# A unit's bank read right behind its round, the second norm one period later, the last round at place 36

### What does this kernel compute?

```
x = x + banded_attention(layernorm(x))            # the "units": two sequences each
x = x + cross_attention(layernorm(x), ctx, mask)  # 16 sequences, one per period
x = x + experts(layernorm(x))
```

### Which lines change?

Round 7 moves from place 44.3 to 36.2. VectorE's pieces that read a round's bank (`band`, `add`, `lo`, `c`, `set`) stand 0.1 behind the round. The second norm's pieces (`stat2`, `aggr2`, `nrm2`, and GpSimd's power for it) and `const` move from places 42.9 to 58.9 of the even period to places 1.9 to 20.9 of the odd one. The store of x1 and the load of the next x come later in the queue that issues DMAs.

```diff
-UNIT_AT = (11.5, 14.5, 16.5, 23.5, 36.2, 11.5, 14.5, 44.3)
+UNIT_AT = (11.5, 14.5, 16.5, 23.5, 36.2, 11.5, 14.5, 36.2)
...
-UNIT_STAGES = ((0, 1.9, "stat1"), (0, 3.9, "aggr1"), (0, 7.9, "nrm1"), (2, 17.3, "band"), (2, 18.9, "max"),
-               (2, 22.1, "recip"), (4, 36.9, "add"), (4, 42.9, "stat2"), (4, 46.9, "aggr2"), (4, 54.3, "nrm2"),
-               (4, 58.9, "const"), (5, 12.2, "lo"), (6, 15.2, "c"), (7, 45.0, "set"))
+UNIT_STAGES = ((0, 1.9, "stat1"), (0, 3.9, "aggr1"), (0, 7.9, "nrm1"), (2, 16.6, "band"), (2, 18.9, "max"),
+               (2, 22.1, "recip"), (4, 36.3, "add"), (5, 1.9, "stat2"), (5, 3.9, "aggr2"), (5, 7.9, "nrm2"),
+               (5, 11.6, "lo"), (6, 14.6, "c"), (5, 20.9, "const"), (7, 36.3, "set"))
...
-        elif kind == "unit" and j in (0, 4):
-            out.append((n + (-6.3 if j == 0 else 12.3), "unit", 0, j))
+        elif kind == "unit" and j in (0, 5):
+            out.append((n - 6.3, "unit", 0, j))
...
-                        if t == 0 and turned_over is not None:
-                            store_x1(sp, w, turned_over, x1_dram)
-                        if t == 4 and turned_over is not None and turned_over + 1 < NU2:
-                            load_x(sp, w, turned_over + 1, x)
                         if t == 5 and turned_over is not None:
                             store_n2(sp, w, turned_over, n2hi_dram, n2lo_dram)
                         if t == 6 and turned_over is not None:
                             turn_c(sp, w, turned_over, c_dram)
+                            store_x1(sp, w, turned_over, x1_dram)
...
+                        if t == 9 and turned_over is not None and turned_over + 1 < NU2:
+                            load_x(sp, w, turned_over + 1, x)
...
-                                unit_gpsimd(pool, w, unit_of(b, j), j // 4)
+                                unit_gpsimd(pool, w, unit_of(b, j), j // 5)
```

### Where does the old version spend its time?

One profiled execution on the slowest core, in us unless ns is written; L12 is line 12 of the kernel. 1 busy time (PEld: TensorE's weight loads), 2 busy tenths in 40 slices (PEclk: granted clock), 3 DMA queues, 4 the chain that ended last, 5 costly groups with the idle time before them and its releaser, 6 DMA issues. The chain is left out here.

```text
span 1583.9 us, 30091 instructions
## 1 busy us (share of the span) xinstructions
PE 1460.1 (92%) x10586; PEld 1406.2 (89%) x10586; DVE 1130.9 (71%) x2764; ACT 881.6 (56%) x1663; POOL 991.3 (63%) x1125
## 2 busy tenths in 40 slices
PE   7779999999999999999999999999999999966696
PEld 6669999999999999999999999999999999965585
DVE  1358777877787777777786868687868686759465
ACT  1145565565656565656565656565656565626353
POOL 1267575767576767676676757675757675525564
PEclk9589999999999999999999999999999999977898
DMA  3111111111111111211111111111111101024322
GB/s 81 49 36 54 40 57 36 55 48 53 38 52 48 53 34 41 60 41 52 32 61 43 55 36 55 39 52 33 51 39 53 33 32 34 10 75 130 90 62 90
DMA packets 99935, 80.46 MB, mean 51 GB/s; under 512 B 16882, under 2 KB 98603, under 8 KB 99787
## 3 DMA queue, kind: packets, MB, share of 16 engines
q1 hardware_dynamic: 97178, 74.16, 15.9%
q0 software_dynamic: 2112, 4.29, 0.8%
q10 hardware_dynamic: 496, 0.10, 0.0%
HBM read 67.37 MB, written 11.15 MB: 50 GB/s over the span
## 5 line engine op out<-in xcount | busy, mean ns | idle before, releaser
L1033 ACT CAST pT_hi<-banks 128x512 fp32r<-128x512 f32 (+1 forms) x672 | 363.2, 544 | 321.3 <-PE banks L1212 316.1
L1107 DVE TENSOR_TENSOR pT_lo<-banks,pT_hi 128x512 fp32r<-128x512 f32 (+1 forms) x576 | 359.4, 627 | 236.6 <-ACT pT_hi L1033 230.6
L964 POOL TENSOR_SCALAR probs<-probs,row_inv 128x1408 f32<-128x1408 f32 x192 | 278.8, 1452 | 235.3 <-DVE row_inv L1099 235.0
L942 POOL TENSOR_SCALAR bias<-mask,c_all 128x1444 f32<-128x1444 uint8 (+1 forms) x208 | 307.1, 1476 | 118.8 <-DVE nmax L1092 108.9
L1212 PE MATMUL banks<-ident,probs 128*128 128x128 f32 (+1 forms) x2304 | 364.8, 274 | 10.2 <-POOL probs_half L966 4.8
L1236 PE MATMUL banks<-pT_hi,ctx_hi 128*128 128x256 f32 (+1 forms) x1056 | 327.6, 310 | 2.6 <-DVE ctxT_lo L1133 2.6
L1024 ACT ACTIVATE probs<-probs,nmax 128x1448 f32<-128x1448 f32 x192 | 289.9, 1510 | 56.3 <-DVE nmax L1092 55.8
L1236 PE MATMUL banks<-pT_lo,ctx_hi 128*128 128x256 f32 (+1 forms) x1056 | 302.0, 286 | 0.0
L1236 PE MATMUL banks<-pT_hi,ctx_lo 128*128 128x256 f32 (+1 forms) x1056 | 301.8, 286 | 0.0
L1212 PEld LDWEIGHTS banks<-ident,probs 128*128 128x128 f32 (+1 forms) x2304 | 270.0, 140 | 23.5 <-DVE pT_lo L1107 12.0
L1196 PE MATMUL banks<-ctxT_hi,qh 128*128 128x362 f32 x832 | 241.1, 371 | 10.1 <-POOL ql L1001 9.9
(11 more groups left out here) (284 smaller groups left out, 2352.0 us busy)
## 6 DMA issues: line engine op xcount, KB each, us to landing
mask<-in_mask_BxSxS_bk SPq DMA_DIRECT2D x192, 180.5 KB
nat<-in_ctx SPq DMA_DIRECT2D x16, 704.0 KB
up_raw<-in_L_ffn_W SPq DMA_DIRECT2D x32, 128.0 KB, 2.2
xs_dram<-empty SPq DMA_DIRECT2D x20, 130.0 KB, 1.7
rows<-xs_dram SPq DMA_DIRECT2D x10, 260.0 KB, 2.9
down_raw<-in_L_ffn_W SPq DMA_DIRECT2D x16, 128.0 KB, 2.4
t_both<-yk_dram SPq DMA_DIRECT2D x3, 512.0 KB, 4.8
mask<-in_mask_BxSxS_bk SPq DMA_DIRECT2D x16, 90.2 KB
```

Of the source, the lines that this page charges most:

```text
L942: pool.tensor_scalar(bias[(t + i) % 2][0:n, 0:SK], masks[m % MSLOTS][0:n, :], MASKED, c_all[0:n, bb, t:t + 1], ALU.mult, ALU.add).then_inc ...
L964: pool.tensor_scalar(prob(j)[0:n, 0:FIRST], prob(j)[0:n, 0:FIRST], rinv[0:n, s:s + 1], 1.0, ALU.mult, ALU.mult)
L1033: act.copy(pT_hi[tslot(i, j)][:, 0:width], banks[:, T_BANK + j % 2, 0:width]).then_inc(turned_hi, 1)
L1107: dve.tensor_tensor(p_lo, turn, p_hi.bitcast(F32), ALU.subtract).then_inc(turned_lo, 1)
```

### How long did it take before?

| | before |
|---|---|
| time, median of 3 (lowest to highest) | 1580.31 us (1580.31 to 1582.99) |
| the profiled execution's own time | 1585.67 us |
| its span | 1583.9 us |
| TensorE matmul busy | 1460.1 us (92%) |
| VectorE busy | 1130.9 us (71%) |
| GpSimd busy | 991.3 us (63%) |
| ScalarE busy | 881.6 us (56%) |
| DMA engines, mean over the span | 51 GB/s |
| mean granted TensorE clock | 0.963 |

### Did it help?

The edit saved 0.51% of the run time.

The changed kernel takes 1573.58 us (median of 5 runs, 1573.0 to 1574.19) against 1580.67 us (1580.31 to 1584.12) for the kernel before on the same chip. The ratio is 0.9949 with an interval of 0.9935 to 0.9964: faster by 0.5%, or 8 us by the ratio and 7 us by the medians.

The account below looks back on a forecast made before the run. TensorE was taken to bound the stretch between 150 and 1350 us, so only its few waits counted. The terms 4.5 + 2.7 + 7 - 5 gave about 9 us off 1580.3: 1571 us, range 1565 to 1580.

Parts of the forecast that it names:

- The addition ahead of one difference: Behind round 4, in each of seven later units: one difference fewer stands before the addition, 0.65 us each, 4.5 us gained.
- Round 7 at the place of round 4: Round 7 leaves a place with 5.2 us of waits in seven units; 2.5 us given back for a copy, 2.7 us net.
- The second norm into the next period: Its pieces leave the crowded query-preparation stretch, 7 us gained, and enter a stretch with little TensorE idling, 5 us lost.
- The strongest way to the other side: Moved norm pieces cost 2.69 us a unit in their new stretch, 19 against 14 us gained: 1585 us; slower by over 0.2%: 0.12.
- The stores and loads that moved with the norm: They have ten places or more to spare in their new positions, so nothing was expected of them.

### Why was the prediction right, and where its steps were wrong?

The forecast was 1571 us, 9 us faster; 1573.6 us came, 7 to 8 us faster. The direction and the size of the sum held. One of its three terms held too; the other two missed in opposite directions and nearly cancelled: round 7 gave 4.6 us more than forecast, the norm's move about 3.7 us less (a gain of 2 forecast, a ratio of 1.0011 or 1.7 us of loss measured, with an interval that includes no change). That the sum came so near is in good part luck.

The main cause of the gain is that two readings of the bank that rounds and preparations share no longer stand in TensorE's way. With round 7 and its copy moved alone, the kernel took 7.3 us less (ratio 0.9954, 0.9939 to 0.9969); with the addition moved up alone, 4.4 us less (0.9972, 0.9958 to 0.9986). The second norm's move alone gave 1.0011 (0.9997 to 1.0025), no gain, and in the trace a loss of 1.4 us between the first and the last projection. There the three parts add up to -4.2 - 7.5 + 1.4 = -10.3 us, and the whole change shows -9.3 us; where the 1.0 us between them goes was not traced.

**The addition ahead of one difference: 4.5 us forecast, 4.4 us measured.** The size was read from the timeline: the difference that no longer stood before the addition takes 0.65 us, and in the trace TensorE's next transposition gained 0.66 us. Since a single instruction on VectorE decided when the bank came free, its duration was the gain.

**Round 7 at the place of round 4: 2.7 us forecast, 7.3 us measured.** What failed is the size of what is gained. The forecast took only the wait before the round, 5.2 us in seven, and set an estimated 0.35 us a unit against it for the copy. It left out two waits. One, 2.6 us, is for a part of the context's preparation and lies between the new and the old place; with round 7's own time now ahead of it, TensorE comes later and 0.3 us of it stayed. The other is the wait of the query preparation for the copy (0.25 us a unit by the row of its weight load). A removed wait is also longer in truth than in its row: with the two traces laid over one another, the wait before the round was worth 0.80 us a unit (0.74 by its row), that for the context 0.49 us (0.33). The estimate for the copy was sound: its wait reads 0.22 us in its row and cost 0.39 us, and 0.13 us more were lost behind it.

**The second norm into the next period: 2 us of gain forecast (7 gained, 5 lost), nothing to a small loss measured.** Both halves were mis-sized. Laid over one another, the traces show 2.0 us gained a unit (1 forecast) and 2.2 us lost (0.74 forecast). On the side of the gain the rows gave 1.4 us a unit, of which the forecast counted 1 without saying why. On the side of the loss it took the idle time of one window, the 21 us at the start of the odd period, for the delay. Its figure for the window was near (TensorE's idle time there rose from 0.28 to 0.97 us, 1.02 forecast), but the three delays inside add up to 1.26 us, and two more, 0.46 and 0.25 us, come behind the window's end. A wait that the product's row puts at 0.25 us delayed TensorE by 0.42 us, one of 0.42 by 0.60 us, presumably because products overlap and the last one's modelled end reaches into the wait. The move brought three more such small waits a unit: 27 and 7 in the list of waits for the steps' differences against 13.

What the forecast didn't see at all is why the norm's scalings are dear at both places. They were thought of as VectorE's load; the runs show them as VectorE's wait until GpSimd is through. Cut to 8 of 128 columns in the kernel before, the pair of scalings still took 1.82 us (1.88 before) and the kernel gained 1.6 us (ratio 0.999, 0.9978 to 1.0001, which doesn't exclude no gain). Replaced there by two fills, the stretch took 0.08 us and the kernel gained 7.4 us (0.9953, 0.9939 to 0.9966). In the kernel before, the pair begins together with GpSimd's scaling of the probabilities; in the changed one it stands behind the reciprocal that releases the next such GpSimd instruction, so the move met the same collision. With the scaling put ahead of the reciprocal in the changed kernel, the pair took 0.60 instead of 1.65 us and the kernel 1565.2 us, 8 us less than the changed one.

The strongest way to the other side that was named, the moved pieces costing in their new stretch what they had cost in the old one, came true in its mechanism (2.2 us lost against 2.0 us gained a unit; its price was 2.69 us). It didn't make the kernel slower because removing them from the old stretch gave more than was counted, and round 7 gave 4.6 us more than forecast.

The stores and loads that moved with the norm were given nothing, and the move as a whole, DMAs included, changed the time by a ratio of no more than 1.0025 at the upper end; they weren't tried apart. What stays open are the three losses that the scaling ahead of the reciprocal didn't take back: 0.24, 0.46 and 0.25 us a unit. Ahead of the second stands the constants' addition, which at its new place took 1.51 us instead of 0.77 us, again beside GpSimd's scaling; that it is the cause is argued and not shown, since no run moved it alone. The first norm's scaling collides in the same way in every kernel here (1.31 to 1.33 us for the first of the pair, 0.34 us when free), and no run tried it at an earlier place either.

### What carries over to other kernels?

Where engines share a bank in turn, find the one instruction that stands ahead of the reading and reorder it; its duration is the gain to expect, as here with 0.65 us read and 0.66 us gained. Before moving a piece because its engine is busy, ask what its duration is made of: if the same form takes 0.34 us in one place and 1.6 us in another, it is waiting, and the move takes the wait along unless the order against the other engine changes too. A sum of idle times from a profile's rows is too low where waits are short; lay the two traces over one another by instruction, and read the delay there.

### What did the runs show of the hardware?

A VectorE scaling from SBUF to SBUF (two pointer scalars, 100x128 f32) took 0.33 us at its shortest and 1.59 us at its longest in the kernel before, and the long ones (1.31 us and more) end 0.08 us behind a GpSimd instruction that runs beside them. The Trainium skill, page "SBUF — State Buffer", section "Who interferes with whom", says that a `tensor_scalar` in a two-port mode and a GpSimd instruction take a shared port pair one at a time, and that the one that issues later fully blocks until the other's instruction is over. The traces agree in the full block (1.82 us for the pair at 8 columns, 0.60 us at 128 when GpSimd starts afterwards); that the scaling runs in such a mode here, no trace shows. On who came first they don't decide: in the kernel before the pair began 0.01 us ahead of the GpSimd scaling that it outlasted (1123.55 and 1123.56) and still was the one that waited, but an earlier GpSimd instruction ran until 1123.58.

The same section of the Trainium skill says that a VectorE instruction with two SBUF inputs contends with a GpSimd instruction that reads SBUF. The constants' addition is of that kind, and the trace of the changed kernel agrees: it took 1.51 us beside a GpSimd instruction of 1.45 us that had begun 0.22 us earlier, against 0.42 us at its shortest. Where it stood before it took 0.77 us beside such an instruction that had begun 0.95 us earlier. In both places it ends 0.27 us behind the GpSimd instruction.

```profile
1157.91 1.45 POOL L963 TENSOR_SCALAR probs<-probs,row_inv 128x1408 f32<-128x1408 f32 x1 [1.81 <-DVE row_inv L1098]
...
1158.13 1.51 DVE L467 TENSOR_TENSOR unit_x<-unit_x,const_row 100x256 f32<-100x256 f32 x1
```
